# Expert results scattered inside the loop and loaded back plainly, in place of indexed gathers after it

### What is the reference?

```python
def _moe_forward(x, w_router, w_gate, w_down):          # second block
    topk_gates, topk_idx = jax.lax.top_k(gates, TOP_K)   # TOP_K = 2
    capacity = math.ceil(N / N_EXPERTS * CAPACITY_FACTOR)
    keep = jnp.take_along_axis(expert_mask, topk_idx, axis=1) > 0
    topk_gates = topk_gates * keep
    hidden = jax.nn.silu(xf @ w_gate.T)
    for e in range(N_EXPERTS):
        y = y + combine[:, e:e + 1] * (hidden @ w_down[e].T)

def _L3_ffn_ref(x, gate_w, w1, w2):                      # last block
    combine = jnp.sum(jax.nn.one_hot(top_idx, N_EXPERTS) * top_w[..., None], axis=-2)
    h = jax.nn.silu(jnp.einsum('bsd,edf->ebsf', x, w1))
    y = jnp.einsum('ebsf,efd->ebsd', h, w2)
    out = jnp.einsum('ebsd,bse->bsd', y, combine)
# in both cases: x = x + result
```

### Which lines change?

Each result tile is written from its buffer by an indirect DMA of GpSimd to rows of a DRAM table `pairs`, one row for each (token, choice); the place of a row is worked out in the first block beside `token`, by a third column in `place` that carries choice + 1. Slots that hold no pair get an index past the bounds and are skipped. Where pairs are dropped, the table is first filled with zeros. GpSimd issues the first gathers of the loop at once and each later one behind a scatter. After the loop SP brings the table back in 8 plain loads.

```diff
-    rows = [np.arange(MAX_TILES + 1) * P, np.arange(P), np.arange(ITEMS) // CHOICES, np.arange(EXPERTS) * CAPACITY_TILES * P]
+    rows = [np.arange(MAX_TILES + 1) * P, np.arange(P), np.arange(ITEMS) // CHOICES, np.arange(EXPERTS) * CAPACITY_TILES * P,
+            np.arange(ITEMS) % CHOICES + 1]
...
-    y_rows = nc.dram_tensor(f"{stage}_y_rows", (n_tiles * P, D), F32).ap()
+    pairs = nc.dram_tensor(f"{stage}_pairs", (P * ITEMS, D), F32).ap()
...
-    in_tile = sb("in_tile", [P, ITEMS, n_tiles])
+    in_tile = sb("in_tile", [P, ITEMS, n_tiles], BF16)
...
             sp.dma_start(c_rows.rearrange("(t p) d -> p t d", p=P), c_all[:]).then_inc(c_kept, 16)
+            if dropping:
+                sp.wait_ge(s.ones_set.sem, s.ones_set.at(0))
+                for g in range(GROUPS):
+                    sp.dma_start(in_pairs[:, g * ITEMS // GROUPS:(g + 1) * ITEMS // GROUPS, :], rows[:, 0:ITEMS // GROUPS, :]).then_inc(cleared, 16)
+
+        @block.gpsimd
+        def _(p):
+            if dropping:
+                p.memset(rows[:, 0:ITEMS // GROUPS, :], 0.0).then_inc(s.ones_set.sem, 1)
+            p.wait_ge(s.in_tile_ready.sem, s.in_tile_ready.at(0))
+            p.tensor_tensor(place[:, :, 2, :], in_tile[:], const[:, of_choice].unsqueeze(2).broadcast_to((P, ITEMS, n_tiles)), ALU.mult)\
+             .then_inc(s.choice_placed.sem, 1)
...
-            dve.link(v.tensor_copy(token_f[:], ps[2][:, 0:n_tiles]))
-            v.scalar_tensor_tensor(token[:], ps[2][:, n_tiles:2 * n_tiles], float(P), token_f[:], ALU.mult, ALU.add)
+            dve.link(v.tensor_copy(flat(of_slot[:]), ps[2][:, 0:3 * n_tiles]))
+            v.scalar_tensor_tensor(token[:], of_slot[:, 1, :], float(P), of_slot[:, 0, :], ALU.mult, ALU.add)
+            v.tensor_scalar(empty[:], of_slot[:, 2, :], 0.0, 2.0 * P * ITEMS, ALU.is_equal, ALU.mult)
+            dve.link(v.scalar_tensor_tensor(pair_f[:], of_slot[:, 0, :], float(ITEMS), of_slot[:, 2, :], ALU.mult, ALU.add))
+            dve.link(v.scalar_tensor_tensor(pair_f[:], of_slot[:, 1, :], float(CHOICES), pair_f[:], ALU.mult, ALU.add))
+            v.scalar_tensor_tensor(to_pair[:], pair_f[:], -1.0, empty[:], ALU.add, ALU.max)
...
             p.wait_ge(c_kept, 16)
-            for g in range(3):
-                for t in range(until[g], until[g + 1]):
-                    p.indirect_dma_start(rows[:, t, :], None, c_rows, bass.IndirectOffsetOnAxis(ap=token[:, t:t + 1], axis=0))\
-                     .then_inc(gathered[g], 16)
-
-        @block.sync
-        def _(sp):
-            with sp.Fori(0, turns) as turn:
-                for j in range(WIDTH):
-                    sp.wait_ge(s.y_copied.sem, s.y_copied.at(turn, j + 1))
-                    sp.dma_start(y_rows.rearrange("(t p) d -> p t d", p=P)[:, bass.ds(turn * WIDTH + j, 1), :].rearrange("p t d -> p (t d)"),
-                                 y[:, j, :]).then_inc(stored[j].sem, 16)
+            if dropping:
+                p.wait_ge(cleared, 16 * GROUPS)
+            for t in range(until[2]):
+                gather(t)
+            for t in range(n_tiles):
+                turn, j = divmod(t, WIDTH)
+                p.wait_ge(s.y_copied.sem, s.y_copied.at(turn, j + 1))
+                p.indirect_dma_start(pairs, bass.IndirectOffsetOnAxis(ap=to_pair[:, t:t + 1], axis=0), y[:, j, :], None,
+                                     bounds_check=P * ITEMS - 1, oob_is_err=False).then_inc(scattered[j], 16)
+                if t:
+                    landed(t - 1)
+                if until[2] + t < n_tiles:
+                    gather(until[2] + t)
+            landed(n_tiles - 1)
...
-                act_.wait_ge(stored[m.j].sem, stored[m.j].at(m.turn, 0))
+                act_.wait_ge(s.y_free.sem, s.y_free.at(m.turn, m.k - WIDTH))
...
+            sp.wait_ge(s.y_free.sem, s.y_free.base)
+            for t in range(TILES):
+                sp.dma_start(rows[:, 0:ITEMS, :].rearrange("p (b t c) d -> p b t (c d)", b=BATCH, c=CHOICES)[:, :, t, :],
+                             in_pairs.rearrange("p (b t c) d -> p b t (c d)", b=BATCH, c=CHOICES)[:, :, t, :]).then_inc(returned[t], 16)
...
-            for one in stored:
-                p.wait_ge(one.sem, one.base)
-            for t in range(TILES):
-                for b in range(BATCH):
-                    for c in range(CHOICES):
-                        i = (t + b * TILES) * CHOICES + c
-                        p.indirect_dma_start(rows[:, i, :], None, y_rows, bass.IndirectOffsetOnAxis(ap=back[:, i:i + 1], axis=0))\
-                         .then_inc(returned[t], 16)
...
-                v.wait_ge(returned[t], 16 * BATCH * CHOICES)
+                v.wait_ge(returned[t], 16)
```

More of the change, by code:

```diff
@@ L145, in __init__ @@
         self.y_copied = new("y_copied")
-        self.y_stored0 = new("y_stored0")
-        self.y_stored1 = new("y_stored1")
-        self.y_stored2 = new("y_stored2")
+        self.y_free = new("y_free")
+        self.in_tile_ready = new("in_tile_ready")
+        self.choice_placed = new("choice_placed")
         self.prep_ready = new("prep_ready")
@@ L1765, in experts @@
     c_rows = nc.dram_tensor(f"{stage}_c_rows", (ALL_TILES * P, D), F32).ap()
-    y_rows = nc.dram_tensor(f"{stage}_y_rows", (n_tiles * P, D), F32).ap()
-    values, (of_p, to_p, of_item, of_base) = expert_constants()
+    pairs = nc.dram_tensor(f"{stage}_pairs", (P * ITEMS, D), F32).ap()
+    values, (of_p, to_p, of_item, of_base, of_choice) = expert_constants()
     const, p_col, tri32 = given.const, given.p_col, given.tri32
@@ L1781, in experts @@
     in_row = sb("in_row", [P, ITEMS, P], BF16)
-    place = sb("place", [P, ITEMS, 2, n_tiles], BF16)
-    token_f = sb("token_f", [P, n_tiles])
+    place = sb("place", [P, ITEMS, 3, n_tiles], BF16)
+    of_slot = sb("of_slot", [P, 3, n_tiles])
+    empty = sb("empty", [P, n_tiles])
+    pair_f = sb("pair_f", [P, n_tiles])
     token = sb("token", [P, n_tiles], U32)
-    back = sb("back", [P, ITEMS], U32)
+    to_pair = sb("to_pair", [P, n_tiles], U32)
     rows = sb("rows", [P, max(n_tiles, ITEMS), D])
@@ L1803, in experts @@
     returned = [e.dma_sem(f"{stage}_returned{t}") for t in range(TILES)]
+    scattered = [e.dma_sem(f"{stage}_scattered{j}") for j in range(WIDTH)]
+    cleared = e.dma_sem(f"{stage}_cleared")
+    in_pairs = pairs.rearrange("(p i) d -> p i d", i=ITEMS)
     cuts = [0, 1, turns * 9 // 16, turns - 1]
@@ L1806, in experts @@
     until[0] = 0
-    begin(1, s.sums_psum, s.placed, s.prep_psum)
+    begin(1, s.sums_psum, s.placed, s.prep_psum, s.ones_set, s.in_tile_ready, s.choice_placed)
     with nc.Block() as block:
@@ L1818, in _ @@
             pe.wait_ge(s.placed.sem, s.placed.at(0, 2))
+            pe.wait_ge(s.choice_placed.sem, s.choice_placed.at(0))
             for i in range(ITEMS):
-                mm = pe.matmul(ps[2][:, 0:2 * n_tiles], in_row[:, i, :], place[:, i, :, :].rearrange("p c n -> p (c n)"),
+                mm = pe.matmul(ps[2][:, 0:3 * n_tiles], in_row[:, i, :], place[:, i, :, :].rearrange("p c n -> p (c n)"),
                                start=i == 0, stop=i == ITEMS - 1)
@@ L1877, in _ @@
                                      const[:, of_p][:, 0:n_tiles + 1].unsqueeze(1).broadcast_to((P, ITEMS, n_tiles + 1)), ALU.is_gt))
-            v.tensor_tensor(in_tile[:], above[:, :, 0:n_tiles], above[:, :, 1:], ALU.subtract)
+            v.tensor_tensor(in_tile[:], above[:, :, 0:n_tiles], above[:, :, 1:], ALU.subtract).then_inc(s.in_tile_ready.sem, 1)
             dve.link(v.tensor_reduce(high[:], above[:], AX.X, ALU.add))
@@ L1886, in _ @@
              .then_inc(s.placed.sem, 1)
-            v.tensor_scalar(back[:], slot[:], -1.0, 0.0, ALU.add, ALU.max)
             v.wait_ge(s.prep_psum.sem, s.prep_psum.at(0))
-            dve.link(v.tensor_copy(token_f[:], ps[2][:, 0:n_tiles]))
-            v.scalar_tensor_tensor(token[:], ps[2][:, n_tiles:2 * n_tiles], float(P), token_f[:], ALU.mult, ALU.add)
-    end(1, s.sums_psum, s.prep_psum)
+            dve.link(v.tensor_copy(flat(of_slot[:]), ps[2][:, 0:3 * n_tiles]))
[4 more added lines that the diff above has]
+            v.scalar_tensor_tensor(to_pair[:], pair_f[:], -1.0, empty[:], ALU.add, ALU.max)
+    end(1, s.sums_psum, s.prep_psum, s.ones_set, s.in_tile_ready, s.choice_placed)
     s.placed.base += 2
@@ L1896, in experts @@
         + (() if dropping else (s.up_w_ready,))
+    three += (s.y_free,)
     begin(WIDTH, *three)
-    stored = (s.y_stored0, s.y_stored1, s.y_stored2)
-    begin(16, *stored)
     def expert(pe, m):
@@ L1908, in _ @@
         def _(p):
-            p.wait_ge(c_kept, 16)
-            for g in range(3):
-                for t in range(until[g], until[g + 1]):
-                    p.indirect_dma_start(rows[:, t, :], None, c_rows, bass.IndirectOffsetOnAxis(ap=token[:, t:t + 1], axis=0))\
-                     .then_inc(gathered[g], 16)
-        @block.sync
-        def _(sp):
-            with sp.Fori(0, turns) as turn:
-                for j in range(WIDTH):
```

(25 more changed lines are left out.)

### Where does the old version spend its time?

How to read it: one execution, slowest core, us unless ns; L and a number is a source line. 1 busy time by engine, 2 the same in 40 slices (tenths; PEclk the granted TensorE clock), 3 DMA queues, 4 the chain that set the end, 5 groups by cost and what they waited for, 6 DMA issues and landing times. The chain is left out here.

```text
span 2132.4 us, 31972 instructions
## 1 busy us (share of the span) xinstructions
PE 1626.3 (76%) x9560; PEld 1211.1 (57%) x9561; DVE 1113.6 (52%) x2565; ACT 757.2 (36%) x1808; POOL 469.6 (22%) x483
## 2 busy tenths in 40 slices
PE   5965999999999999999978288199253599526990
PEld 4652666666666666666656278078131376415990
DVE  3335666666665666666646400567766665531222
ACT  1212554454555545455532022044162133102330
POOL 1012222222112222222211310611314100051005
PEclk9977999999999999999985589599585699557995
DMA  5001000000000000000020211430100000121114
GB/s 201 0 0 46 1 1 0 0 0 0 1 21 27 1 0 0 0 0 0 1 98 21 80 44 41 118 159 0 30 0 0 3 0 0 34 72 50 37 34 123
DMA packets 30065, 66.49 MB, mean 31 GB/s; under 512 B 6438, under 2 KB 21815, under 8 KB 28460
## 3 DMA queue, kind: packets, MB, share of 16 engines
q1 hardware_dynamic: 23900, 48.99, 6.3%
q0 software_dynamic: 6096, 16.65, 2.9%
HBM read 51.04 MB, written 14.59 MB: 31 GB/s over the span
## 5 line engine op out<-in xcount | busy, mean ns | idle before, releaser
L1062 PE MATMUL banks<-l_ffn_h2T,l_ffn_w 128*128 128x128 f32 (+1 forms) x1536 | 183.9, 278 | 32.2 <-ACT l_ffn_h2T L1175 32.2
L1062 PEld LDWEIGHTS banks<-l_ffn_h2T,l_ffn_w 128*128 128x128 f32 (+1 forms) x1536 | 172.7, 181 | 42.7 <-issue 38.8
L987 PE MATMUL banks<-l_ffn_in_wqkv,l_ffn_hT 128*128 128x512 f32 x384 | 191.7, 610 | 2.0 <-issue 1.1
L1155 ACT ACTIVATE l_ffn_work<-banks,l_ffn_att_bias,l_ffn_att_scale 128x256 f32<-128x256 f32 x256 | 140.5, 568 | 51.9 <-DVE l_ffn_att_bias L1296 51.9
L1009 PE MATMUL banks<-l_ffn_kT,l_ffn_qT 128*128 128x512 f32 x256 | 132.8, 601 | 0.0
L258 POOL TENSOR_TENSOR rstd<-mean_var,neg_half 128x1 f32 (+1 forms) x80 | 46.0, 575 | 346.5 <-DVE mean_var L251 346.3
L1295 DVE TENSOR_REDUCE l_ffn_att_top<-banks 128x2 f32<-128x512 f32 x128 | 88.5, 692 | 62.3 <-PE banks L1009 62.3
L2048 POOL DMA_INDIRECT l_experts_rows<-l_experts_y_rows,l_experts_back x64 | 62.0, 969 | 264.8 <-DMA l_experts_y_rows<-l_experts_y 245.9
L1185 ACT ACTIVATE l_ffn_gate<-banks,l_ffn_layer_cols 128x128 f32<-128x128 f32 x192 | 59.7, 362 | 135.5 <-PE banks L1062 135.5
L2008 DVE COPY l_route_c_all<-l_ffn_in_w 128x1024 f32 x39 | 27.2, 697 | 148.7 <-PE banks L1941 96.7
L1071 PE MATMUL banks<-l_ffn_in_w,l_ffn_ff 128*128 128x256 f32 (+1 forms) x384 | 99.6, 388 | 0.0
(11 more groups left out here) (378 smaller groups left out, 3712.1 us busy)
## 6 DMA issues: line engine op xcount, KB each, us to landing
l_ffn_in_w<-in_L_w SPq DMA_DIRECT2D x2, 4096.0 KB, 21.1
l_experts_y_rows<-l_experts_y SPq DMA_DIRECT2D x63, 128.0 KB, 1.7
l_ffn_in_down<-in_L_down SPq DMA_DIRECT2D x1, 4096.0 KB, 13.5
l_experts_c_rows<-l_route_c_all SPq DMA_DIRECT2D x2, 2048.0 KB, 8.3
l_ffn_in_wqkv<-in_L_wqkv SPq DMA_DIRECT2D x1, 3072.0 KB, 11.8
l_ffn_w<-in_L_w SPq DMA_DIRECT2D x2, 1364.0 KB, 7.0
x_res<-in_x SPq DMA_DIRECT2D x4, 512.0 KB, 5.4
l_ffn_rot<-in_rotary SPq DMA_DIRECT2D x2, 1024.0 KB, 4.8
```

The source lines that it names most:

```text
L987: mm = pe.matmul(ps[:, m.bank + 1 + n, :], hT[:, m.b, m.odd, ch, 1 - ch:P + 1 - ch], wqkv[:, bass.ds(m.layer, 1), ch, n * INNER:(n + 1) * ...
L1062: mm = pe.matmul(ps[0:FW[j], m.bank + j // 2, to:to + P], w1[:, ch, at:at + FW[j]], h2T[:, ch, m.b, :], start=(j % 2, n, ch) == (0, 0, 0), ...
L1155: ex = nc.scalar.activation(work[:, m.b, slot, :], ps[:, m.bank + slot // 2, (slot % 2) * 2 * P:(slot % 2 + 1) * 2 * P], ACT.Exp, bias=bia ...
```

### How fast was the old version?

| | |
|---|---|
| time, median of 3 runs | 2136.28 us (2135.91 to 2136.47) |
| the profiled execution's own time | 2134.24 us |
| its span | 2132.4 us |
| busy PE, DVE, ACT, POOL | 76%, 52%, 36%, 22% |
| `experts_rows` gathered from `y_rows` (L2048) | 64 times, 62.0 us busy |
| `experts_rows` gathered from `c_rows` (L1912) | 63 times, 60.7 us busy |
| mean granted PE clock | 0.867 |

### Faster or slower?

Run time went down by 2.7%.

The changed kernel takes 2077.39 us (median of 8 runs, 2074.03 to 2079.47) against 2136.09 us before (8 runs, 2133.22 to 2137.45). The ratio is 0.9725 with a 95% interval of 0.9714 to 0.9736: 58.7 us less.

A forecast was written before the change was run, and what follows sets the result against it. TensorE was taken to set both expert loops, with GpSimd's gathers alone on the path after them. Terms 22 + 16 + 18 - 7 gave 49 us less: 2087 us, between 2064 and 2110, chance of faster 0.90.

The forecast's parts named there:

- The last stage's tail: After the last stage's loop: gathers replaced by one scatter (4 us) and plain loads (17 us), tail from 45 to some 22.
- The middle stage's tail: After the middle stage's loop: the same gathers go, but VectorE's statistics then trail the loads; 16 us less.
- The opening wait: At both loop starts: shorter gather bursts end ScalarE's wait up to 19 and 11 us sooner, if it ends with them.
- Added work: Five small VectorE operations ahead of each loop, 1 us each stage, plus 5 us for the middle stage's zeros; 7 more.
- The loop bears a scatter and a gather a tile: In the loops: scatter and gather at some 1.25 us each fit in a tile's 3.73 us; three buffers bear later freeing.
- The way to slower: In the loops: GpSimd's landing waits become serial, 5.2 us a tile, some 93 us more, about 2198 us; slower's chance 0.07.

### Why was the prediction right?

The main cause is that the change takes two stretches off the path that were filled by GpSimd's back-to-back gathers: the 32 gathers behind each loop, and the last 9 and 15 gathers of the run that opens each loop. With the changed kernel's tails but all gathers in one opening run, the kernel took 2104.96 us; with the old tails but the shorter opening run it took 2103.74 us, both against 2135.38 us before. So each half is worth about 30 us. Apart they gain 31.6 and 30.4 us, 62.0 in sum, which agrees with the 58.7 us of both together, as the 95% interval of each is some 4 us to either side. The prediction of 49 us less (2087 us, between 2064 and 2110) had both halves and the right sign; its sum was 10 us short.

- *The last stage's tail, 22 us less.* Measured 19.2. (The prediction's own terms, 45 less 4 and 17, give 24.) Two parts of this term were off. One scatter and its landing were put at 4 us, but from the end of the last result's copy to the first load 9.6 us pass, of which 6.4 are a drain of GpSimd at the block's end that the loads, which stand in the next block, wait for. The loads then don't set the end: VectorE's adds run without a pause from the second load to the last.
- *The middle stage's tail, 16 us less, with VectorE's statistics trailing the loads.* Measured 16.2 up to the next stage's first matmul. VectorE works without a pause from the first landing, about 3 us for each of the 8 steps.
- *The opening wait, 18 of a possible 30 us.* This is the term that was mis-sized. The long wait does end with the run of gathers, as the prediction supposed with an if, and nearly the whole 30 came back: 8.9 us in the middle stage and 19.3 in the last. With the order alone put into the kernel before, 31.6 us were won. The loops themselves are 2.3 and 1.6 us shorter too, which was not in the prediction and can't be put down to the order: with all gathers in one opening run the middle loop took 84.1 us as well, against 84.3 in the changed kernel and 86.6 before.
- *Added work, 7 us.* Measured 3.1 and 2.2 ahead of the two loops. The stores of the zeros cost nothing: four stores of 1 MB are issued until 1191 us, land 10.5 us later by the median, and the first gather starts at 1207.2. The time lies in the slot block. The matmuls that place the slots carry half as many columns more (1.46 to 2.10 us in the middle stage), a cast of VectorE that the block waits for rose from 0.16 to 1.61 us beside GpSimd's 1.80 us memset of the zeros, so by these rows the zeros do cost about 1.5 us, and four small operations more follow. The cast before, then the memset and the cast after:

```profile
1184.70 0.16 DVE L1829 CAST l_experts_tri<-l_ffn_in_tri 128x128 bf16<-128x128 f32 x1
...
1184.70 1.80 POOL L1826 MEMSET l_experts_rows<- 128x2048 f32 x1 [32.94 <-POOLq L1703]
1184.97 1.61 DVE L1848 CAST l_experts_tri<-l_ffn_in_tri 128x128 bf16<-128x128 f32 x1
```

- *The loop bears a scatter and a gather a tile.* It did: the loops are no longer than before. The way to slower, landing waits that become serial with scatter and gather, didn't happen; GpSimd waited for ScalarE's result before nearly every scatter (61 of 63), so it was hardly ever behind.
- *Not in the prediction:* 3.2 us more between the stages, where no code changed. There TensorE's granted clock was 0.83 in the first 50 us after the middle stage, 0.91 before; the stage starts 24 us earlier, and the clock, after short rises, stayed at 2.4 GHz only from some 23 us into it on, instead of 12. That this is the reason was read from the rows and not tried.

What holds up the loop's start during the run is only half settled. With one gather in flight at a time the first Silu waited 0.99 us for TensorE, with as many rows brought by SyncE's plain loads 1.74 us, and in the last stage's dense run of 39 gathers 13.79 us, the second Silu 24.71 us. So it takes a dense run of GpSimd's gathers, and neither the bytes nor a gather as such. The first wait ended in the midst of that run. The second ended after it: in the last stage of the kernel before, of the changed one, and of the two with one half of the change each, the last packet of the run had ended 2.1 to 2.8 us before the second Silu began. These are the rows of the kernel before:

```profile
1897.50 4.61 PE L1941 MATMUL banks<-l_experts_rowT,l_route_c_all 128*128 128x128 f32 x32
1901.94 0.38 PE L1929 MATMUL banks<-ident,l_experts_row 128*128 128x128 f32 x2
1913.20 0.60 ACT L1977 ACTIVATE l_experts_upT<-banks 128x512 f32<-128x512 f32 x1 [13.79 <-issue]
1913.95 3.78 PE L1950 MATMUL banks<-l_ffn_in_w,l_experts_upT 128*128 x8 [11.62 <-issue]
1938.52 0.60 ACT L1977 ACTIVATE l_experts_upT<-banks 128x512 f32<-128x512 f32 x1 [24.71 <-remote]
1939.01 0.37 ACT L1972 COPY l_experts_rowT<-banks 128x256 f32<-128x256 f32 x1
1939.26 0.39 ACT L1982 COPY l_experts_y<-banks 128x256 f32<-128x256 f32 x1
```

TensorE issued the up products of the first two tiles from 1897.50 on, the two transposes of the third tile at 1901.94, and after the first Silu the eight down products of the first tile. At the second wait, what came late were the signals of these matmuls (the semaphores that ScalarE waits for) and not the matmuls themselves. ScalarE's second Silu waits for the up product, its copy at 1939.01 for the transposes and its copy at 1939.26 for the down products, and all three start within 0.74 us. Had TensorE itself been held until 1938.5, the transposes and the down products would still have lain ahead then, 0.22 and 1.73 us by the rows of the settled loop. The trace's record of the three signals agrees: 1938.41, 1938.46 and 1938.55. What holds a signal back stays open, and for the first wait it isn't shown whether the matmuls or the signal came late.

The Trainium skill (DMA: Bandwidth & Descriptors, section SWDGE vs HWDGE vs iDMA) says that GpSimd's transfers have their descriptors written by software into rings in SBUF, and SyncE's have not. The runs agree that the two kinds differ, by 17.0 against 55.6 us from the first transfer to the first result in the last stage; which step of the software's way matters no run shows. The Trainium skill (SBUF — State Buffer, section Who interferes with whom) says that VectorE's casts in the two-port modes and GpSimd lock each other out, which fits the cast's 0.16 and 1.61 us: it ends at 1186.58, 0.08 us behind the memset. That this cast ran in such a mode no row shows. The same section says that TensorE never waits for another engine at these ports; the rows above agree, in that TensorE's matmuls had run and only their signals came late.

### What carries over to other kernels?

Where a serial run of indexed gathers ends a stage, look whether the producer can scatter instead: the scatters hide in the loop, and the way back is a plain load. Don't let GpSimd issue all its gathers ahead of a loop only because it can. Here the gathers that weren't needed yet delayed the first tiles by about 28 us, and feeding them one behind each finished tile cost nothing. There may be more to win at this place: in the changed kernel the first result still comes 25.9 us (middle stage) and 36.3 us (last) after the first gather, where with plain loads in place of the gathers it came after 14.5 and 17.0 us. What waits for the end of a block with many indirect DMAs also pays for GpSimd's drain, here 4.0 and 6.4 us.

### What did the runs show of the hardware that was not expected?

- A dense run of GpSimd's gathers (one every 1.25 us) held back what waits for TensorE: in the kernel before, the two waits in the last stage were 13.79 and 24.71 us, the first into the midst of the run, the second until 2.6 us after its last packet, though by then the matmuls had run. At one gather in about 3 us, each issued when the one before had landed, they were 0.99 and 1.26 us.
- GpSimd's drain at the end of a block takes about 0.08 us for each indirect DMA issued since the drain before it, even when all have landed: 2.01 us after 24, 6.43 us after 78. In the changed kernel 4.0 and 6.4 us of this lie on the path.
- Reading 128 KB tiles by SyncE's plain loads went at one every 0.5 us (39 issued in 19.3 us), against one every 1.25 us by GpSimd's gathers.
